# The end of the last attention batch divided, and the expert weights spread by matrix products

**Trace summary.** One profiled execution on the slowest core, in us unless ns is written; L12 is line 12 of the kernel. 1 busy time (PEld: TensorE's weight loads), 2 busy tenths in 40 slices (PEclk: granted clock), 3 DMA queues, 4 the chain that ended last, 5 costly groups with the idle time before them and its releaser, 6 DMA issues. The chain is left out here.

```text
span 417.7 us, 8088 instructions
## 1 busy us (share of the span) xinstructions
PE 374.5 (90%) x2716; PEld 176.3 (42%) x2716; DVE 274.2 (66%) x582; ACT 200.8 (48%) x387; POOL 116.9 (28%) x197
## 2 busy tenths in 40 slices
PE   4877899999999999999999877787979999999985
PEld 3644145445345345345345334344456433333332
DVE  3133567777878878878878878866334365655665
ACT  0133255455455455555555556345725565555521
POOL 4050202405515515415415416325300730000000
PEclk9999699999999999999999999968958999999999
DMA  6989800901801800900000000000000010011112
GB/s 153 221 159 217 166 2 29 176 0 42 164 0 37 165 0 27 174 0 0 0 0 2 2 1 2 0 2 1 2 0 0 3 27 14 14 26 27 27 27 50
DMA packets 29085, 20.42 MB, mean 49 GB/s; under 512 B 12376, under 2 KB 28928, under 8 KB 29056
## 3 DMA queue, kind: packets, MB, share of 16 engines
q1 hardware_dynamic: 28448, 19.91, 23.8%
q10 hardware_dynamic: 608, 0.12, 0.2%
HBM read 17.93 MB, written 2.10 MB: 48 GB/s over the span
## 5 line engine op out<-in xcount | busy, mean ns | idle before, releaser
L777 DVE TENSOR_REDUCE rmax<-Sp 128x1 f32<-128x1024 f32 x64 | 78.2, 1222 | 32.7 <-PE Sp L1135 32.7
L1135 PE MATMUL Sp<-eT,G 64*64 64x512 f32 x512 | 72.7, 634 | 18.1 <-issue 14.7
L503 ACT ACTIVATE PT<-PTp 128x512 f32<-128x512 f32 (+2 forms) x96 | 43.5, 489 | 51.7 <-PE PTp L1150 51.6
L402 POOL TENSOR_SCALAR_AFFINE_SELECT EP<-EP 128x128 f32<-128x128 f32 x64 | 23.1, 361 | 145.8 <-ACT EP L556 145.8
L556 ACT ACTIVATE EP<-Sp,negm 128x128 f32<-128x128 f32 (+3 forms) x64 | 47.7, 745 | 17.0 <-DVE negm L779 16.3
L787 DVE SCALAR_TENSOR_TENSOR EP<-Sp,EP 128x128 f32<-128x128 f32 (+3 forms) x64 | 48.0, 750 | 7.5 <-POOL EP L402 7.3
L1150 PEld LDWEIGHTS PTp<-ident,EP 128*128 128x128 f32 x288 | 33.1, 148 | 46.1 <-issue 38.8
L1150 PE MATMUL PTp<-ident,EP 128*128 128x128 f32 x288 | 47.0, 293 | 4.1 <-DVE EP L787 2.8
L1168 PE MATMUL MM<-PT,e 128*64 128x512 f32 (+1 forms) x192 | 35.2, 502 | 1.0 <-ACT PT L503 0.8
L1135 PEld LDWEIGHTS Sp<-eT,G 64*64 64x64 f32 x512 | 15.3, 134 | 45.7 <-issue 45.7
L979 DVE SCALAR_TENSOR_TENSOR PT<-PTp,negc,XW 128x512 f32<-128x512 f32 x30 | 21.1, 746 | 18.1 <-PE PTp L1305 12.3
(11 more groups left out here) (264 smaller groups left out, 586.4 us busy)
## 6 DMA issues: line engine op xcount, KB each, us to landing
XW<-in_x_dram SPq DMA_DIRECT2D x6, 1024.0 KB, 9.4
X<-in_x_dram SPq DMA_DIRECT2D x6, 1024.0 KB, 11.1
out_dram<-xc SPq DMA_DIRECT2D x16, 128.0 KB, 2.0
XW<-in_x_dram SPq DMA_DIRECT2D x2, 576.0 KB, 8.7
X<-in_x_dram SPq DMA_DIRECT2D x2, 576.0 KB, 14.5
XW<-in_x_dram SPq DMA_DIRECT2D x2, 448.0 KB, 11.8
X<-in_x_dram SPq DMA_DIRECT2D x2, 448.0 KB, 13.4
EP<-in_L_tok_W_dram SPq DMA_DIRECT2D x2, 144.0 KB, 3.5
```

The costliest lines, as they stand in the source:

```text
L402: pool.affine_select(out=blk_, in_=blk_, compare_op=ALU.is_ge, fill=0.0, base=0, pattern=[[-1, 128]], channel_multiplier=1).then_inc(tri_d ...
L503: return act.activation(dst, src, ACT.Copy)
L777: dve.reduce_max(rmax[:, t:t + 1], Sp[t % 2][:, :], AX).then_inc(max_done, 1)
L1135: ins = pe.matmul(Sp[t % 2][64 * s:64 * s + 64, CH * c:CH * c + CH], G[q][rows, 128 * t + 64 * s:128 * t + 64 * s + 64], eT[q][rows, :], **ON)
```

**Old kernel.**

| | us |
|---|---|
| median of 3 runs | 421.0 (420.65 to 423.73) |
| the profiled execution | 419.53 |
| its span | 417.7 |
| PE busy, DVE, ACT, POOL | 374.5, 274.2, 200.8, 116.9 |
| mean granted TensorE clock | 0.958 of full speed |

**Computes.**

```python
h = patches(x) -> rfft -> @ W.T                      # 8 batches, 1024 tokens of 64 features
h = concat([cls_tok, h])                             # one class token per batch ahead of them
# attention, causal, one head; M is 0 where the score is 0 or above the diagonal
E = layernorm(h);  Q, K, V = E @ WQ.T, E @ WK.T, E @ WV.T
A = exp(QK/8 - max) * M;  A = A / (sum(A) + 1e-9);  h = h + A @ V
# feed-forward with 8 experts; the gate is one softmax per token, from a mean over the batches
e = layernorm(h)
w = softmax(mean(e, axis=0) @ Wr + br)               # (1025, 8)
y_e = relu(bn2(relu(bn1(e @ W1_e + b1_e)) @ W2_e + b2_e)) @ Wo_e + bo_e      # for each expert
h = h + sum_e w_e * y_e
```

**Modification.** The last batch's second half is cut into tiles 4 to 6 and tile 7 (`u_last`): the first part's products run in tile 6's turn, ahead of tile 7's transposes. The residual and its row sum are one DVE operation per tile (`last_add`), with POOL's term added beforehand. The layer norm runs in two halves A and B, with squares in sq. facc's last step moves from POOL to DVE. The transposition of batch 6's normed tokens moves from tile 7 to tile 6 and into M0. The bias product (now 16 products, for both token halves) moves into batch 6, tile 6; its addition into batch 7, tile 0. The weights are transposed as they are (gwp, four transposes and one for the class token) and spread by products with a 0/1 matrix `pick`, which POOL makes at the start. layer2(0, 1) writes to M0 and M1.

```diff
+            for r in range(2):
+                rows = slice(64 * r, 64 * r + 64)
+                pool.tensor_copy(pick[rows, :, :, :], eye2[rows, 0:2 * NEXP].rearrange("p (c a s) -> p a c s", c=2, s=2)[:, :, :, r]
+                                 .unsqueeze(3).to_broadcast([64, NPAIR, 2, D])).then_inc(pool_steps, 1)
...
             body(NB - 1, 1, last=True)
+            last = Hb(NB - 1, QG, QG)
+            pool.wait_ge(a0_done, 2 * NB)
+            pool.tensor_tensor(pv[:, :, :], bc(pz[:, 4, :], D), bct(v0B[:, :], QG), ALU.mult).then_inc(pv_done, 1)
+            pool.wait_ge(pv_done, 2 * NB)
+            pool.tensor_tensor(last, last, pv[:, :, :], ALU.add).then_inc(pool_steps, 1)
             class_rstd()
-            add_rest(NB - 1, 1)
-            ln2_rstd(NB - 1)
+            for name, half in (("A", slice(0, QG)), ("B", slice(QG, NT))):
+                pool.wait_ge(dve_steps, nth("t_ss" + name, 1))
...
+            def last_add(t, o):
+                dve.scalar_tensor_tensor(out=H[:, b, D * t:D * t + D], in0=o, scalar=pz[:, 3, t - QG:t - QG + 1],
+                                         in1=H[:, b, D * t:D * t + D], op0=ALU.mult, op1=ALU.add,
+                                         accum_out=st2[:, 0, t:t + 1]).then_inc(dve_steps, 1)
...
+            act.wait_ge(pe_steps, nth("t_u46", 1))
+            copy(UT[:, 0:3 * 128], M1[:, 0:3 * 128]).then_inc(act_steps, 1)
             pt_copy(b, NT - 1)
-            h1_pair(0, 0)
+            last_sq("A", slice(0, QG))
+            act.wait_ge(pe_steps, nth("t_u7", 1))
+            copy(UT[:, 3 * 128:CH], M0[:, 0:128]).then_inc(act_steps, 1)
+            h1_half(0, 0, 0)
+            last_sq("B", slice(QG, NT))
+            h1_half(0, 0, 1)
             h1_pair(0, 1)
...
+            def bias_rows():
+                pe.wait_ge(ld_ffn, 16 * 11)
+                pe.wait_ge(h_done, NB)
+                for c in range(2):
+                    for e in range(NEXP):
+                        k = 24 * e + 8 - 8 * c
+                        ins = pe.matmul(M0[0:2 * NEXP, 128 + D * c:128 + D * c + D], c2sel[:, k:k + 16], Wof[0:64, e, :],
+                                        start=(e == 0), stop=(e == NEXP - 1))
...
+                    if t == 6 and not y_next and not last:
+                        bias_rows()
+                    if t == 6 and last:
+                        pe.wait_ge(dve_steps, nth("k_max", 1))
+                        e2_turn(b - 1, M0)
+                        pe.wait_ge(pt_done, NCH * b + 10)
+                        pe.wait_ge(ot_done, 2 * b + 1)
+                        u_last(0, 2, M1, 0)
...
             def weight_rows(i):
-                pe.wait_ge(dve_steps, nth("q_gx", i + 1))
...
-                for t in range(NT):
-                    ins = pe.transpose((MM, Sp[0], Sp[1], MM)[i][:, 128 * t:128 * t + 128], gx[i % 2][:, t, :], ident[:, :])
+                for r in range(2):
+                    rows = slice(64 * r, 64 * r + 64)
+                    ins = pe.matmul(L1p[1 - i % 2][r], pick[rows, i, :, :], wT[rows, :], **ON)
```

More of the change, by code:

```diff
@@ L85, in tower @@
         e32 = [sb(f"e32_{i}", [128, NT, D]) for i in range(2)]
-        prod = sb("prod", [128, NT, 2, D])
+        gwp = sb("gwp", [128, QG, 2, 64])
+        pick = sb("pick", [128, NPAIR, 2, D])
+        bo2 = sb("bo2", [64, 2, D])
         xc2 = sb("xc2", [128, NT, D])
@@ L453, in body @@
                             ln2_rstd(b - 1)
-                        if t == 7:
+                        if t == 7 and not last:
                             feat_sum(b - 1)
@@ L460, in body @@
                         add_rest(b, 0)
-                    if t == 5 and last:
+                    if t == 4 and last:
                         class_h()
@@ L883, in body @@
                         smax(b, q, t + 1)
+                    if t == 6 and last:
+                        class_arg(b, q, 1)
                     mask(b, q, t)
+                    if t == 0 and last:
+                        dve.wait_ge(pe_steps, nth("q_bo", 1))
+                        dve.tensor_tensor(bo2[0:2 * NEXP, :, :], M0[0:2 * NEXP, 128:256].rearrange("p (c d) -> p c d", c=2),
+                                          bo2[0:2 * NEXP, :, :], ALU.add).then_inc(dve_steps, 1)
                     if t == NT - 1 and not last:
@@ new lines, in _ @@
+            A, B = slice(0, QG), slice(QG, NT)
+            dve.wait_ge(h2_done, 2 * NB - 1)
+            dve.reduce_sum(st2[:, 0, A], Hb(b, 0, QG), AX).then_inc(dve_steps, 1)
+            dve.wait_ge(dve_steps, nth("t_sumA", 1))
+            last_centre("A", A)
+            dve.wait_ge(pool_steps, nth("t_pvs", 1))
+            dve.wait_ge(pe_steps, nth("t_o46", 1))
+            for t in range(QG, NT - 1):
+                last_add(t, M1[:, D * (t - QG):D * (t - QG) + D])
+            last_ss("A", A)
@@ L940, in _ @@
-            ln2_ss(b)
+            dve.wait_ge(e2t_done, NB - 1)
+            dve.wait_ge(facc_done, NB - 1)
+            dve.tensor_tensor(facc[:, 0, :], facc[:, 0, :], E2T[:, b - 1, :], ALU.add).then_inc(facc_done, 1)
+            dve.wait_ge(e2t_ready, NB - 1)
+            last_e(0, A).then_inc(dve_steps, 1)
+            last_e(1, B).then_inc(e2_done, 1)
             dve.wait_ge(pe_steps, nth("q_lf", 1))
@@ L1152, in p_turn, with u_last @@
                     ins.then_inc(pt_ready, 1)
+            def u_last(first, last, bank, c0):
+                for k in range(QG + last + 1):
+                    lo, hi = 128 * max(first, k - QG), 128 * last + 128
+                    top = D if k % 4 in (1, 2) else 0
+                    ins = pe.matmul(bank[top:top + D, c0 + lo - 128 * first:c0 + hi - 128 * first], e32[1][:, place(k), :],
+                                    PT[1][:, k, lo:hi], start=(k < 2), stop=(k in ((4, 6) if last == 2 else (6, 7))),
+                                    skip_group_check=True)
+                ins.then_inc(pe_steps, 1)
             def u_group(b, q, g):
@@ L1374, in _ @@
                     rows = slice(64 * s, 64 * s + 64)
[L1375 removed]
+                    ins = pe.matmul(PTp[s][0:64, 8 * p:8 * p + 8], W2f[rows, p, :], h1c[rows, p, :], **ON)
             ins.then_inc(pe_steps, 1)
[L1377 to L1378 removed]
+            e2_turn(b, M1)
+            layer1(1, 0)
             pe.wait_ge(e2t_done, at(NB))
+            pe.wait_ge(dve_steps, nth("q_lga", 1))
             for i in range(QG):
@@ L1409, in _ @@
             ins.then_inc(pe_steps, 1)
-            layer1(2, 1)
+            layer1(1, 3)
+            layer2(0, 3)
+            layer1(2, 0)
             pe.wait_ge(act_steps, nth("c_y", 1))
             pe.transpose(M1[0:8, 192:192 + D], yTc[:, :], ident[0:64, 0:64]).then_inc(pe_steps, 1)
+            layer1(2, 1)
             layer3(0, 0)
```

260 lines of the change are left out of this document (137 added, 123 removed).

**Predicted.** PE almost alone bounds from `layer3(0, 0)` to the end, 86.3 us in both kernels, so its start decides. +1.5 - 5.9 + 4.6 - 5.6 = -5.4 us, from 421.0 to 415.6 us; 8 in 10 range 410.5 to 420.3.

**Effect.** Change in run time: -1.1%.

| | median, us | range, us | runs | ratio to the kernel before (95% interval) |
|---|---|---|---|---|
| before | 421.18 | 420.11 to 423.73 | 8 | |
| changed | 416.47 | 414.74 to 417.80 | 8 | 0.9885 (0.9852 to 0.9917) |

The change saves 4.7 us; the forecast was 5.4. Taken again on another chip (the last experiment) it saved 3.5 us, ratio 0.9901, so the size is known to about a microsecond. The profiled execution took 414.74 us with a span of 412.8, against 419.53 and 417.7 before. Ratios here leave out disturbed runs, so one can differ a little from the quotient of two medians.

A forecast was written before the change was run, and what follows sets the result against it.

The forecast's parts named there:

- the case forecast: Junction with half clock after `e2_turn`, -5.4 us in all, 415.6 us; chance 0.46.
- start: Kernel start: POOL's added memsets and `pick` copies, 2.5 us, hidden in its idle time, and one small DMA; 0.
- bias products in batch 6: Behind tile 6's transposes on PE: sixteen products delay batch 7's tile 1 scores, nothing absorbs it; +1.5 us, bounds 0 to +2.1.
- the last mask itself: Batch 7's mask 7: class work leaves its way but tile 7's triangle bounds it; gain 0.3 us, ending at 286.1.
- from its end to `e2_turn`: Last mask to batch 7's `e2_turn`: PE's order bounds; 300.9 against 306.76, -5.9 us with the mask, bounds -3.5 and -8.
- `e2_turn` to first weight rows: Gate of batch 7: at half clock PE's groups outlast the softmax; +4.6 us, or +0.3 at full clock.
- weight rows to `layer3(0, 0)`: First `pick` product to `layer3(0, 0)`: 12.4 us instead of 18.0, -5.6 us, bounds -3.5 and -7.
- `layer3(0, 0)` to the end: Tail behind `layer3(0, 0)`: same code, 86.3 us in both kernels.
- The choice of the half clock: After `e2_turn`: half clock taken because small products run from 295 to 302; +4.6 us instead of +0.3.
- The gain is not handed on: Rival, junction: norm early, but PE's waits on ACT keep `e2_turn` and weights late; -0.9, 420.1 us; chance 0.20.
- Full clock through the junction: Rival: PE has fewer gaps after the mask, third stretch costs 0.3 instead of 4.6; 411.3 us; chance 0.24.
- Slower: Rival: clock falls before the junction, from tile 7's transposes, and stays; +9.2 on the forecast, 424.8 us; chance 0.10.

The follow-up runs named there:

- the kernel with both orders: Changed kernel with bias products in batch 6's tile 2 instead of 6 and the first relu's second half ahead of square B: 409.61 us, ratio 0.9729.
- the gate alone: Changed kernel with everything up to batch 7's `e2_turn` in the old order, keeping the new gate and bias products in batch 6: 418.25 us, ratio 0.9902.
- the whole-half kernel: Changed kernel with tile 7 not by itself: tiles 4 to 7 in one group after the last mask, norm still in halves: 419.78 us, ratio 0.9965.
- the two moves: Two single edits of the changed kernel: bias products in tile 2 of batch 6 (413.47 us); first relu's second half ahead of square B (411.77 us).
- the undivided half: Changed kernel with tile 7 not by itself and the first relu's second half ahead of square B: 414.95 us, ratio 0.9865.

**Why the prediction was right.**

The size was right, 5.4 forecast and 4.7 measured, and the case forecast came true: the norm early, the clock half around the gate, the gain from the weights. But one step was off by 3.3 us, and the sum came out so close partly by luck. By its steps, in the profiled executions:

| step | forecast | measured |
|---|---|---|
| start | 0 | 0 |
| bias products in batch 6 | +1.5 | +1.2 |
| the last mask itself | -0.4 | -1.7 |
| from its end to `e2_turn` | -5.5 | -2.2 |
| `e2_turn` to first weight rows | +4.6 | +3.7 |
| weight rows to `layer3(0, 0)` | -5.6 | -5.8 |
| `layer3(0, 0)` to the end | 0 | 0 |

The second and third rows are the forecast's -5.9 (300.9 against 306.76), parted at the mask's end (286.1 forecast against 286.5). Measured, the steps sum to -4.8, the difference of the profiled pair. Of the mask's 1.7 little can be the change's: the mask ended 0.5 us earlier although the bias products had cost 1.2, and attention ahead of it is the same code in both but for these products and the order of the last two tiles. The masks that close the batches tell where the two executions parted. At that of batch 5 the changed kernel was already 1.0 us ahead (224.38 against 225.37), 0.7 of it since PE's first product, which started when its operand had been loaded (4.97 against 5.69). In batch 6 it lost 1.4, with its clock at 0.50 from 240 to 246 where the kernel before had 1.00. In batch 7 it won 1.0 in spite of the bias products. From 262 to 284 the granted clock was 0.77 in the kernel before and 1.00 in the changed one:

```profile
262.00:284.00 22.00, 17.16 (x100) 8.28 (x97) 16.78 (x46) 10.44 (x20) 5.93 (x13) 0.77 0.00 1
```

```profile
262.00:284.00 22.00, 14.97 (x107) 7.42 (x104) 18.42 (x50) 11.65 (x24) 7.36 (x15) 1.00 0.01 1
```

The first row is of the kernel before, the second of the changed one. That load and clock made most of the 1.7 is likely, not shown. So a difference between two executions, which no edit made, hid part of the one bad step; another 0.9 was hidden by the step behind it.

- **The start** was hidden: the two copies for `pick` took 1.43 us together, not 2.5, and POOL still stood idle 5.47 us ahead of the class token's variance.
- **Bias products**: the mechanism and the place are shown by moving them: the 1.2 us between the maxima went. I took the price of sixteen products from the right row, and let nothing absorb it, rightly.
- **From the last mask to `e2_turn`** is the step that failed: "I follow the new order on the old clock", with every group up to 300.9 at full speed. The norm behaved as foreseen (e at 297.8, 6 us ahead of PE, power 1.01, order of waits as written). But the clock was 0.50 from 298 on: from class layer 1 (297.49) to `e2_turn` it took 6.52 us, where the same rows took 4.24 at full clock in the kernel with both orders (296.57 to 300.81), so 2.3 us were lost. And it was 0.57 from 284 to 288, where `u_last` took 3.07 instead of the 2.1 foreseen, another 1.0. Together that is the 3.3 by which the step was off. I had even placed the fall 10 to 18 us after the mask, and it came after 12; but I charged it wholly to the next stretch. The second half of the same error: a fall of clock was treated as beginning at `e2_turn`, though the narrow products that I blamed stand before it.
- **The choice of the half clock** was right by luck as far as its reason goes. I took it because small products run there. With both orders all of these ran at full clock (the 128x16 ones in 1.04 us), and the clock fell behind them. So the runs don't bear the reason out, and what brings the clock down is open.
- **`e2_turn` to the weights**: half clock, PE's groups longer than the softmax, as foreseen; 0.9 less than forecast, since the last 2 us were back at full speed.
- **The weight rows**: 12.2 us for 12.4, in the change and in the gate alone.
- **The rivals.** "The gain is not handed on" is half true: the norm's 6 us of earliness were not, because PE's order was late, and the whole-half kernel shows that the same holds with a later norm. The gate-alone kernel, whose ratio is that of the whole change, says the same of the division. "Full clock through the junction" did not come in the median, but its time is what the best single runs reach: 411.3 forecast, 411.32 for one execution of the changed kernel. The equality is chance: its clock still was at half for 10.2 us. "Slower" did not happen; tile 7's transposes ran at full clock.

What is not settled is what makes the clock fall at one place and not at another. The narrow products seemed to be it, but with both orders they all ran at full clock. Wide ones among them did not prevent the fall. With 1.0 us of PE's wait and 1.2 of the bias delay gone the half clock lasted 6.8 us in one execution, and the changed kernel alone gave 13.7 and 10.2 in two. No run here isolates it. So it is also open why the medians of the two moves fell by more than their waits.

**What to carry to other kernels.**

When an early result is to help, look in the chain for how it reaches the engine that bounds: here it did so only through a relu queued behind a square. Swapping two lines of ACT's order, with the bias products moved to a tile with a gap, gave 7 us more than the change's 4.7, some 2 of them waits that went and most of the rest clock. Follow a wait that an edit removes one step further, too: with the undivided half over half of it came back behind the next engine. Put extra products into a gap about as long as they are (1.96 us into 1.76 cost 0.1 or less), not into one a quarter as long (0.50). And where the granted clock falls in the stretch that bounds, price every step at the clock of its own place, and compare variants by several runs each: one profile of the same code can differ by 3 us.

**What the runs showed of the hardware.**

- The granted clock fell to half within a group and stayed there while PE was busy all the time: in the changed kernel PE was busy 8.22 of the 10 us from 288 to 298, at 1.00, and all of the 14 us from 298 to 312, at 0.50 to 0.52. The groups there with narrow outputs (eight products of 128x16) took 1.89 us at half and 1.03 to 1.04 at full clock.
- The time of a run goes roughly with its mean granted clock: for the changed kernel 0.948 gave 417.4 to 418.9 us, 0.952 to 0.954 gave 415.0 to 417.6, 0.956 to 0.965 gave 414.7 to 415.5, and 0.970 gave 411.32. So one kernel spans 7.5 us with no change in its code.
- A GpSimd operation of 128x4 elements that takes 0.20 us took 1.06 us (L504 at 295.23) beside DVE's addition of 128x512 (295.21 to 295.88) and the first half of e (295.82 to 296.23); it ended at 296.29, as soon as both were done. It is the same long row as the one of DVE in the earlier trace rows, with the engines exchanged. PE did not wait for it. The Trainium skill ("SBUF — State Buffer", section "SBUF: two separate sides") says that DVE and GpSimd share a pair of ports, and that where a DVE operation has two inputs in SBUF and the GpSimd operation reads SBUF too, one of them holds the pair for its whole instruction while the other waits. The trace agrees: both DVE operations have two inputs, and GpSimd's row ended 0.06 us after the second.
- DVE's fused multiply, add and sum (128x64) shows 0.28 us, and its reading of the accumulator 0.08, but the next began 0.21 us after the one before: the rows overlap, and the sum of the durations of three overstates the time that they take.
- GpSimd's power took 1.01 us for 4 columns where it took 1.64 for 8.
